# A pooling layer that carries one number per row, with fp32r masks and a new order of calls

**Profiler page.** How to read it: one execution, slowest core, us unless ns; L and a number is a source line. 1 busy time by engine, 2 the same in 40 slices (tenths; PEclk the granted TensorE clock), 3 DMA queues, 4 the chain that set the end, 5 groups by cost and what they waited for, 6 DMA issues and landing times.

```text
span 240.4 us, 6514 instructions; the slowest of 8 cores (238.9 to 240.4 us)
## 1 busy us (share of the span) xinstructions
PE 213.4 (89%) x2306; PEld 183.3 (76%) x2321; DVE 198.0 (82%) x502; ACT 200.2 (83%) x742; POOL 159.3 (66%) x167
## 2 busy tenths in 40 slices
PE   7998989989999999999999999999999898975430
PEld 2896868877888799989898888989898777764310
DVE  1364789899759978789989998998899889988985
ACT  4589999968998899999999999999898999643420
POOL 3048773837575757875896589667985487773773
PEclk9999999999999999999999999999999999989655
DMA  6990601010101010101001000100010000010012
GB/s 144 320 259 13 153 26 46 0 48 0 46 0 48 1 48 3 44 3 46 0 4 45 3 0 3 44 4 0 4 46 0 0 4 0 4 44 0 25 66 87
DMA packets 5072, 9.80 MB, mean 41 GB/s; under 512 B 560, under 2 KB 944, under 8 KB 5040
## 3 DMA queue, kind: packets, MB, share of 16 engines
q1 hardware_dynamic: 5040, 9.38, 13.0%
HBM read 7.28 MB, written 2.10 MB: 39 GB/s over the span
## 4 chain that ended last, share of the span: by engine, by line
PE 31%; ACT 30%; DVE 24%; issue 7%; POOL 5%; DMA 1%; DVEq 0%; POOLq 0%
ACT probs L709 19%; PE ring L345 8%; PE ring L423 5%; PE scores L388 5%; PE ring L398 4%; ACT pT L723 4%; POOL probs L1325 3%; DVE neg_max L984 3%; PE ring L361 2%; PE ring L411 2%; PE scores L374 2%; ACT oT_hi L727 2%; DVE stats_C L1016 2%; DVE stats_D L1016 2%; DVE result L1033 2%
## 5 line engine op out<-in xcount | busy, mean ns | idle before, releaser
L1325 POOL TENSOR_TENSOR probs<-probs,inv_denom 128x512 f32<-128x512 f32 x64 | 65.7, 1045 | 49.2 <-DVE inv_denom L990 49.2
L709 ACT ACTIVATE probs<-scores,neg_max 128x128 f32<-128x128 f32 x256 | 92.5, 418 | 6.9 <-DVE neg_max L984 6.9
L709 ACT ACTIVATION_READ_ACCUMULATOR probs<-scores,neg_max 128x1 f32 x256 | 65.8, 257 | 0.0
L984 DVE TENSOR_REDUCE neg_max<-scores 128x4 f32<-128x512 f32 x64 | 40.5, 682 | 7.6 <-PE scores L388 7.6
L723 ACT COPY pT<-ring 128x512 f32<-128x512 f32 x64 | 39.3, 683 | 5.4 <-PE ring L398 5.3
L398 PE MATMUL ring<-ident,probs 128*128 128x128 f32 x256 | 35.9, 277 | 3.3 <-POOL probs L1325 1.9
L398 PEld LDWEIGHTS ring<-ident,probs 128*128 128x128 f32 x256 | 28.1, 140 | 10.0 <-issue 3.9
L411 PE MATMUL ring<-pT,v 128*32 128x128 f32 x512 | 18.5, 277 | 1.6 <-ACT pT L723 1.5
L388 PEld LDWEIGHTS scores<-kT,qT 32*128 32x128 f32 x512 | 15.8, 186 | 5.0 <-issue 4.0
L388 PE MATMUL scores<-kT,qT 32*128 32x128 f32 x512 | 18.9, 283 | 0.0
L1290 POOL TENSOR_TENSOR xT_lo<-x_turned,xT_hi 128x512 fp32r<-128x512 f32 x8 | 10.4, 1296 | 10.5 <-ACT xT_hi L672 10.5
(11 more groups left out here) (136 smaller groups left out, 617.6 us busy)
## 6 DMA issues: line engine op xcount, KB each, us to landing
x_turned<-in_x_turned SPq DMA_DIRECT2D x8, 256.0 KB, 3.4
x_in_A<-in_x SPq DMA_DIRECT2D x8, 256.0 KB, 2.8
out<-result SPq DMA_DIRECT2D x7, 256.0 KB, 2.0
stage_A<-in_w_A SPq DMA_DIRECT2D x4, 256.0 KB, 5.5
stage_B<-in_w_B SPq DMA_DIRECT2D x2, 512.0 KB, 9.2
later_rows<-in_later_rows SPq DMA_DIRECT2D x1, 388.0 KB, 10.7
first_rows<-in_first_rows SPq DMA_DIRECT2D x1, 256.0 KB, 7.0
stage_conv<-in_w_conv SPq DMA_DIRECT2D x1, 256.0 KB, 10.6
```

The lines of the kernel that those rows point to most:

```text
L709: last = nc.scalar.activation(probs[s][:, b, h, :], scores[g][:, slot * P:(slot + 1) * P], ACT.Exp, bias=neg_max[s][:, g, slot:slot + 1], ...
L984: nc.vector.tensor_reduce(neg_max[u % 2][:, g, :], scores[g][:].rearrange("p (n k) -> p n k", k=P), AX_X, ALU.max, negate=True).then_inc(m ...
L1325: tt(probs_, probs_, by, ALU.mult).then_inc(probs_ready[b * FC + c], 1)
```

**Starting point.**

| what | value |
|---|---|
| time, median of 3 | 242.84 us (242.53 to 258.45) |
| profiled execution, span of the slowest core | 240.4 us (cores 238.9 to 240.4) |
| TensorE busy | 213.4 us, 89%, 2306 matmuls |
| ScalarE busy | 200.2 us, 83% |
| VectorE busy | 198.0 us, 82% |
| GpSimd busy | 159.3 us, 66% |
| mean granted TensorE clock, cores | 0.959 to 0.968 |

**Reference program.**

```python
x = _layernorm(x + attention_A(x))      # 8 heads, masked by adj, proj, inner norm with gamma/beta: o + ln(o)
x = _layernorm(x + attention_B(x))      # 8 heads, biases, scores + (1 - adj) * -1e9
x = _layernorm(x + norm_adj @ (x @ weight) + bias)
x = _layernorm(x + pool(x, adj, adj, b))

def pool(x, W1, W2, b):                 # W1 = W2 = adj, so A and C differ by b alone
    A = jnp.einsum('od,bdn->bon', W1, x)
    C = jnp.einsum('od,bdn->bon', W2, x) + b[None, :, None]
    pre = A[:, :, None, :] + (C - A)[:, :, :, None]
    return jnp.max(jax.nn.relu(pre), axis=-1)

def _layernorm(x, axis=-1, eps=1e-05):
    m = jnp.mean(x, axis=axis, keepdims=True)
    v = jnp.var(x, axis=axis, keepdims=True)
    return (x - m) / jnp.sqrt(v + eps)
```

**Modification.** Because max over n of relu(A + s) is one number per row, the new kernel carries `relu(max + b)` as one column per graph. Adding a constant to a row does not alter its variance, so layer D's statistics are taken of `x` itself, and `(mean + relu) - relu`, called the centre, is subtracted instead of the mean. The copy out of the bank, the wide shift, the wide rectifying and the wide sum are gone; the bank is released by the row maximum. eps stands as a third column beside mean and variance and is added by a two-element reduction. The masks and the identity for them are fp32r instead of bf16. The lists of calls of all four engines are reordered: first units, `step(u)`, and last units.

```diff
-        ident_bf = sb("ident_bf", [P, P], BF16)
+        ident_r = sb("ident_r", [P, P], F32R)
-        mask = {s: sb(f"mask_{s}", [P, GROUPS, P], BF16) for s in "AB"}
+        mask = {s: sb(f"mask_{s}", [P, GROUPS, P], F32R) for s in "AB"}
...
         def norm_in(s, p):
-            return z_D[p % 2] if s == "D" else {"I": att_out, **z}[s]
+            return x_in("D", p) if s == "D" else {"I": att_out, **z}[s]
...
             def pool_rectify(u, part=0):
-                for b in graphs(u, part):
-                    last = nc.scalar.activation(pool_relu[:, b, :], pool_shift[:, b, :], ACT.Relu, bias=pool_max[:, b:b + 1])
-                last.then_inc(pool_relu_ready, 1)
-            def save_pooled(u, part=0):
...
-                nc.scalar.copy(flat(pooled)[:, cols], bank("pool", u, part)[:, cols]
-                               ).then_inc(emptied_sem("pool", u, part), 1)
+                act.wait_ge(*emptied("pool", u, part))
...
+                nc.scalar.activation(pool_relu[:, of], pool_max[:, of], ACT.Relu, bias=b_pool).then_inc(pool_relu_ready, 1)
...
-                ts(var_eps[s][:, of], mean_var[s][:, of, 1], EPS, None, ALU.add).then_inc(var_ready[s], 1)
+                nc.vector.tensor_reduce(var_eps(s, p)[:, of], mean_var(s, p)[:, of, 1:3], AX_X, ALU.add).then_inc(var_ready[s], 1)
...
             def pool_terms(u, part=0):
-                nc.vector.tensor_reduce(pool_max[:, of], pooled[:, of], AX_X, ALU.max)
-                stt(out=flat(pool_shift)[:, cols], in0=flat(pooled)[:, cols], scalar=b_pool,
-                    in1=flat(pooled)[:, cols], op0=ALU.add, op1=ALU.subtract).then_inc(pool_shift_ready, 1)
+                nc.vector.tensor_reduce(pool_max[:, of], bank("pool", u, part)[:].rearrange("p (b d) -> p b d", b=NB)[:, of],
+                                        AX_X, ALU.max).then_inc(emptied_sem("pool", u, part), 1)
+            def pool_centre(u, part=0):
...
+                for b in graphs(u, part):
+                    last = stt(out=centre_D[p % 2][:, b:b + 1], in0=mean_var("D", p)[:, b, 0:1], scalar=pool_relu[:, b:b + 1],
+                               in1=pool_relu[:, b:b + 1], op0=ALU.add, op1=ALU.subtract)
+                last.then_inc(centre_ready, 1)
...
-            def pool_sum(u, part=0):
-                tt(z_D[p % 2][:, of], pool_relu[:, of], x_in("D", p)[:, of], ALU.add).then_inc(z_ready["D"], 1)
...
             normalise_c(last_unit, 1)
+            pool_centre(last_unit - 1)
+            statistics("D", last_unit, 1)
             pool_terms(last_unit)
-            statistics("D", last_unit - 1)
+            normalise_d(last_unit - 1)
+            pool_centre(last_unit)
             pool_terms(last_unit, 1)
-            normalise_d(last_unit - 1)
-            statistics("D", last_unit)
-            statistics("D", last_unit, 1)
             normalise_d(last_unit)
+            pool_centre(last_unit, 1)
             normalise_d(last_unit, 1)
```

More of the change, by code:

```diff
@@ L195, in gnn_kernel @@
         centred_ready = sem("centred_ready")
-        z_ready = {s: sem(f"z_ready_{s}") for s in "AD"}
+        z_ready = {"A": sem("z_ready_A")}
         stats_ready = {s: sem(f"stats_ready_{s}") for s in norm_of}
@@ L373, in score_mask @@
                         pe.wait_ge(exp_done[g], NB * u)
-                    mm(scores[g][:], ident_bf[:], mask[units[u][0]][:].rearrange("p a b -> p (a b)"),
+                    mm(scores[g][:], ident_r[:], mask[units[u][0]][:].rearrange("p a b -> p (a b)"),
                        start=True, stop=False)
@@ L718, in seed_scores @@
                 act.wait_ge(exp_done[g], NB * u)
-                nc.scalar.copy(scores[g][:], mask[units[u][0]][:].rearrange("p a b -> p (a b)")).then_inc(seeded[g], 1)
+                nc.scalar.copy(scores[g][:], mask[units[u][0]][:].rearrange("p a b -> p (a b)").bitcast(F32)).then_inc(seeded[g], 1)
             def save_probs(u, n):
@@ L747, in pool_rectify @@
             def pool_rectify(u, part=0):
-                p = units[u][1]
-                act.wait_ge(pool_shift_ready, p + 1 + part)
+                p, of = units[u][1], span(u, part)
+                act.wait_ge(*emptied("pool", u, part))
                 if p and part == 0:
-                    act.wait_ge(z_ready["D"], p)
-                for b in graphs(u, part):
-                    last = nc.scalar.activation(pool_relu[:, b, :], pool_shift[:, b, :], ACT.Relu, bias=pool_max[:, b:b + 1])
-                last.then_inc(pool_relu_ready, 1)
-            def save_pooled(u, part=0):
[L758 to L761, removed]
-                nc.scalar.copy(flat(pooled)[:, cols], bank("pool", u, part)[:, cols]
-                               ).then_inc(emptied_sem("pool", u, part), 1)
+                    act.wait_ge(centre_ready, p)
+                nc.scalar.activation(pool_relu[:, of], pool_max[:, of], ACT.Relu, bias=b_pool).then_inc(pool_relu_ready, 1)
             input_hi(0)
@@ L768, in _ @@
             split_weights(2, 3)
+            split_weights(3, 4)
             save_q(0)
+            seed_scores(0, 3)
             save_k(0)
             input_hi(1)
-            split_weights(3, 4)
+            save_v(0)
+            split_weights(BLOCKS_A, BLOCKS_A + 1)
+            exps(0, 0, 1)
+            exps(0, 0, 2)
+            exps(0, 0, 3)
             exps(0, 0, 0)
-            exps(0, 0, 2)
+            exps(0, 1, 3)
+            exps(0, 1, 0)
+            exps(0, 1, 2)
             save_k(1)
[L776 to L781, removed]
+            exps(0, 1, 1)
             save_q(1)
-            exps(0, 1, 1)
             seed_scores(1, 3)
+            save_probs(0, 0)
             save_probs(0, 1)
-            save_v(1)
             input_hi(2)
-            save_v(0)
-            save_probs(0, 0)
-            exps(1, 0, 2)
             save_probs(0, 2)
@@ L794, in _ @@
             heads_hi(0)
-            exps(1, 0, 1)
-            split_weights(BLOCKS_A, BLOCKS_A + 1)
-            exps(1, 0, 3)
+            exps(1, 0, 2)
             split_weights(BLOCKS_A + 1, BLOCKS_A + 2)
             save_columns()
+            exps(1, 0, 3)
+            exps(1, 0, 1)
+            exps(1, 1, 0)
+            exps(1, 1, 2)
+            exps(1, 1, 1)
             exps(1, 1, 3)
-            exps(1, 1, 2)
+            save_q(2)
+            save_k(2)
             seed_scores(2, 3)
-            save_k(2)
@@ L817, in _ @@
+            save_probs(1, 2)
+            exps(2, 0, 1)
+            exps(2, 0, 3)
+            heads_hi(1)
+            input_hi(3)
+            exps(2, 1, 1)
+            save_v(2)
+            exps(2, 0, 0)
             exps(2, 0, 2)
-            input_hi(3)
-            exps(2, 0, 0)
-            exps(2, 1, 1)
             def step(u):
+                if is_unit(u - 1, "B"): exps(u - 1, 1, 0)
+                if is_unit(u - 1, "B"): exps(u - 1, 1, 2)
+                if is_unit(u - 1, "A"): exps(u - 1, 1, 3)
+                if is_unit(u - 1, "B"): exps(u - 1, 1, 1)
@@ L1007, in statistics @@
                     dve.wait_ge(att_out_ready, p + 1)
-                elif s in z_ready:
-                    dve.wait_ge(z_ready[s], p + 1 + part)
+                elif s == "A":
+                    dve.wait_ge(z_ready[s], p + 1)
+                elif s == "D":
+                    dve.wait_ge(normed["C"], p + 1 + part)
                 else:
                     dve.wait_ge(*emptied("proj" if s == "B" else "conv", u, part))
-                if p:
+                if s == "D":
+                    if p >= 2:
+                        dve.wait_ge(normed["D"], p - 1)
+                elif p:
                     dve.wait_ge(*((z_ready["A"], p) if s == "I" else (normed[s], p)))
@@ L1019, in statistics @@
                 for b in graphs(u, part):
-                    last = nc.vector.bn_aggr(mean_var[s][:, b, :], stats[s][:, b, :])
+                    last = nc.vector.bn_aggr(mean_var(s, p)[:, b, 0:2], stats[s][:, b, :])
                 last.then_inc(mean_ready[s], 1)
@@ L1023, in statistics, with normalise @@
                 of = span(u, part)
-                ts(var_eps[s][:, of], mean_var[s][:, of, 1], EPS, None, ALU.add).then_inc(var_ready[s], 1)
-            def normalise(s, u, part, to, taken):
+                if s == "I" and p == 0:
+                    dve.wait_ge(eps_ready, 1)
+                nc.vector.tensor_reduce(var_eps(s, p)[:, of], mean_var(s, p)[:, of, 1:3], AX_X, ALU.add).then_inc(var_ready[s], 1)
+            def normalise(s, u, part, to, taken, centre):
                 dve.wait_ge(rstd_ready[s], units[u][1] + 1 + part)
@@ L1032, in normalise, with means @@
                 for b in graphs(u, part):
-                    last = ts(to[:, b, :], norm_in(s, units[u][1])[:, b, :], mean_var[s][:, b, 0:1], rstd[s][:, b:b + 1],
+                    last = ts(to[:, b, :], norm_in(s, units[u][1])[:, b, :], centre[b], rstd(s, units[u][1])[:, b:b + 1],
                               ALU.subtract, ALU.mult)
                 last.then_inc(normed[s], 1)
```

(124 more changed lines are left out.)

404 lines of the change are left out of this document (188 added, 216 removed).

**Forecast.** The prediction took TensorE to bound the middle and VectorE to be the busy engine at the end. It summed 242.8 - 3.2 - 1.0 - 1.5 + 0.5 = 237.6, rounded up to 237.8 us, between 233.0 and 242.0 (8 in 10).

**Effect.** Slower: a run takes 2.4% more time than it did.

The new kernel takes 248.1 us (median of 4, 246.99 to 249.42) against 242.69 us of the kernel before on the same chip: ratio 1.0244, 95% interval 1.0209 to 1.0279. It is slower by 2.4%, although its VectorE, ScalarE and GpSimd have less to compute.

A forecast was written before the change was run, and what follows sets the result against it.

The forecast's parts named there:

- The step that failed: All engines' queues: the new order of calls, with stalls no row shows, only rounds 237.6 up a little, to 237.8 us.
- the term for the middle: From 30 to 200 us: operands that come sooner gain 1.5 us.
- TensorE bounds the middle, so relief elsewhere doesn't come back one for one: From 120 to 150 us: TensorE busy 29.36 of 30 us, idle only 0.6, so other engines' savings mostly don't shorten the time.
- VectorE sheds 6.1 us of shifts: Pool shifts taken from VectorE, put at 5.2 us in the wide calls; none of it comes back one for one.
- The fp32r masks cost 0.5 us: TensorE's 49 mask matmuls: slower in fp32r than bf16 but pipelined, so 0.5 us is charged for all.
- The end gives 3.2 us behind the last product and 1 us around it: After the last pooling product 4.8 us shrink to 1.6, saving 3.2; VectorE's lighter tail saves about 1 us more.
- The strongest way to the slow side: In-order queues: an engine waits 0.5 us for a late operand in each of 16 units, about 247 us; slower by over 2%: 0.06.
- a net 1.0 and 4.2: Middle: 1.5 us gained less 0.5 for the masks; end: 3.2 and 1.0 us, 4.2 saved.

**Why the prediction was wrong.**

It forecast 237.8 us, 2% faster, and allowed 233 to 242; the kernel took 248.1, 2.4% slower.

The step that failed is the one on the new order of calls, "whose stalls no row shows", which the sum put at a rounding of 0.2 us. The order cost 5.4%, some 12 us: with the old order of first lists and step, and all the rest of the change, the kernel took 235.8 us. By it the term for the middle failed too: 1.5 us were to be gained there by operands that come sooner, and from the fifth unit to the fifteenth the new kernel lost 6.2 us, after 3.6 up to the fifth.

**The main cause is that the new order of calls puts VectorE's normalisations where GpSimd is in the midst of a wide operation on SBUF, and VectorE's operation then doesn't end before that is done.** A normalisation of 128x256 takes 0.40 us alone; in the middle of the new kernel (110 to 170 us) those of layer C took 1.34 to 1.38 us each and those of layer D 1.05 to 1.39. Each of the 163 that were held up on the 8 cores ended 147 to 157 ns after a wide operation of GpSimd. Summed over 50 to 190 us VectorE was held up for 14.2 us per core, 12.2 of them in normalisations, against 5.4 and 1.8 before. Three runs bear this out. With three calls of the step moved and nothing else (GpSimd's root for layer D put ahead of its wide operations, its residual of B at the end of the step, VectorE's normalisation of D ahead of that of B), the hold-up fell to 4.7 us, the loss from the fifth to the fifteenth unit from 6.2 to 1.3 us, and the kernel took 0.998 of the time before instead of 1.024. With the old order of first lists and step the hold-up was 2.6 us, and nothing was lost there. And with GpSimd's wide operations cut to 2 columns in both kernels (which leaves out part of the computation), the new one gained 6.8 us between these units and the one before 0.8.

The hold-up is not the whole cost of the new order. Moving the three calls gave back 2.6 of the 5.4%. Most of the rest is lost at the start: VectorE's first reciprocal of the third unit comes 4.1 us late, 3.7 with the three calls moved, and 0.1 with the old first lists. Which call of the new first lists does it was not isolated.

- *TensorE bounds the middle, so relief elsewhere doesn't come back one for one:* right. But what follows from it was read on one side only: an engine close behind the bound, as VectorE at 27.3 of 30 us, becomes the bound as soon as some of its operations double. TensorE loaded weights 1511 times from 50 to 190 us where it had 1580.
- *VectorE sheds 6.1 us of shifts:* it did, against 2.9 us of new centres, and the eps additions shrank, those of layer C from 576 to 157 ns on average (as reductions they were not held up), yet its busy time rose from 198.0 to 200.7 us. The hold-up appears as busy time, not as a wait.
- *The fp32r masks cost 0.5 us:* not refuted. Their matmul took 420 ns instead of 380; back in bf16 the kernel took 1.0209 of the time before instead of 1.0244, and the intervals overlap.
- *The end gives 3.2 us behind the last product and 1 us around it:* right. From the last product's start to the last normalisation's end it took 2.2 us instead of 5.4, and from unit 16 to the end the new kernel gained 5.2 us on the one before.
- *The strongest way to the slow side, an engine late by 0.5 us in each of 16 units, 247 us:* this is about what came, in size; its mechanism, a late operand, was not. The engine had its operands and was held up all the same. It got too small a chance: the profile before already showed the effect, with an addition of two eps values at 576 ns on average, while the shortest of that shape took 169.

Without the new order of first lists and step the sum would have been cautious: the kernel that took 235.8 us is 6.4 us ahead by the traces, 1.3 at the sixteenth unit and 5.1 behind it, where the forecast had a net 1.0 and 4.2.

Open: what in the new first lists costs some 4 us, and the further 2 to 3 us lost where the new first lists met the old step.

**What to carry to other kernels.**

When a list of calls is reordered, look at pairs of VectorE and GpSimd operations that now run at the same time, not only at who waits for whom: compare the mean of each group with its shortest, since a hold-up on SBUF is counted as busy. A `tensor_scalar` right behind the semaphore that GpSimd gives before it turns to a wide operation meets that operation: between 50 and 190 us 56 of the 64 normalisations of layer C on the 8 cores did. Give GpSimd its small work there, and its wide work where VectorE reduces or reads PSUM. Test an arithmetic change with the old order first: here it was worth 2.8% (0.972), with the fp32r masks and the new end of the lists, and the new order of first lists and step cost 5.4% on top (1.0244 / 0.972).

**What the runs showed of the hardware that was not expected.**

- How long a hold-up lasts can be read off. A normalisation of 128x256 that meets a wide GpSimd operation takes 0.40 us or what is left of that operation plus 0.15 us, whichever is longer: so it was, within 7 ns, for all 762 that began under one, or less than 20 ns ahead of it, on the 8 cores of the eight kernels. One that begins with less than 0.25 us left loses nothing.
- GpSimd's short operations don't hold VectorE up, long as they take. All 22 normalisations of the new kernel that began under a root of 2 columns, which takes 0.7 us, took 0.40. The rule of the Trainium skill, SBUF — State Buffer, "Who interferes with whom", that GpSimd has the ports for its whole instruction, thus holds here for its wide operations and not for these; the measurement decides.
- Small operations of VectorE are held up as well: an addition of 2 elements per partition took up to 1.3 us before, and the same sum as a reduction 155 to 159 ns in all its 43 executions. The Trainium skill, SBUF — State Buffer, "Who interferes with whom", says that a reduction never contends on trn2; the trace agrees, also for the 40 of these reductions on the 8 cores that began with over 0.4 us of a wide GpSimd operation left (154 to 160 ns).
- An operation of VectorE with one input in PSUM, begun with as much left, took at most 0.06 us more than the shortest of its kind in the new kernel; one with both inputs in SBUF (`centred`) 0.5 to 1.1 us more.
